# Softmax of a gated cross-attention layer: the shift by the maximum moves from VectorE into ScalarE's exponential

**Trace summary.** The page is one execution under the profiler, slowest core; times in us unless marked ns, Lnnn a source line. Parts: engine busy times, 40 slices in busy tenths (PEclk is TensorE's granted clock), DMA queues, the critical chain, the costliest instruction groups (busy, mean ns, idle before and its releaser), DMA issues.

```text
span 1110.4 us, 21818 instructions
## 1 busy us (share of the span) xinstructions
PE 1059.3 (95%) x7632; PEld 629.3 (57%) x7632; DVE 915.5 (82%) x1653; ACT 486.6 (44%) x837; POOL 456.0 (41%) x594
## 2 busy tenths in 40 slices
PE   3799999999999978899999999999999999999998
PEld 3777878787878743344444444444444444444444
DVE  6788888888888867888888878888888887888867
ACT  5456666666666634333333433333333343333221
POOL 4457676767676733223323322322332332233120
PEclk9899999999999999999999999999999999999999
DMA  6111111111111000322332232232223223223213
GB/s 207 40 41 55 40 54 41 53 42 55 49 45 42 25 1 19 62 64 45 62 63 54 45 71 64 45 71 64 45 60 63 57 45 71 64 45 71 64 37 81
DMA packets 144209, 61.68 MB, mean 56 GB/s; under 512 B 128283, under 2 KB 130587, under 8 KB 144181
## 3 DMA queue, kind: packets, MB, share of 16 engines
q1 hardware_dynamic: 143461, 61.22, 22.8%
q10 hardware_dynamic: 720, 0.09, 0.1%
HBM read 21.71 MB, written 8.39 MB: 27 GB/s over the span
## 4 chain that ended last, share of the span: by engine, by line
PE 59%; DVE 1%; ACT 1%; POOL 1%; issue 0%; DMA 0%; SPq 0%; ACTq 0%; POOLq 0%; DVEq 0%
PE down_ps L1527 20%; PE gate_ps L1504 19%; PE up_ps L1504 19%; PE late_ps L1544 1%; DMA hTl<-h_l 0%; DVE h_neg L1343 0%; ACT squares L1189 0%; ACT z L1195 0%; DVE z_x L1299 0%; DVE h_x L1337 0%; POOL f_rstd L1133 0%; ACT h_h L1224 0%; ACT row L1185 0%; DVE z_amax L1285 0%; SPq L1087 0%
## 5 line engine op out<-in xcount | busy, mean ns | idle before, releaser
L1146 POOL TENSOR_TENSOR h_q<-h_neg,h_nscale 128x768 f32<-128x768 f32 (+1 forms) x62 | 99.9, 1611 | 323.6 <-DVE h_neg L1343 323.6
L1504 PE MATMUL gate_ps<-Fh,zTh 128*128 128x512 f16 (+1 forms) x384 | 139.5, 363 | 3.5 <-ACT silu L1212 2.3
L1504 PE MATMUL up_ps<-Fh,zTh 128*128 128x512 f16 (+1 forms) x384 | 139.5, 363 | 2.3 <-DVE h L1320 2.3
L1504 PE MATMUL up_ps<-Fl,zTh 128*128 128x512 f16 (+1 forms) x384 | 139.5, 363 | 0.0
L1504 PE MATMUL gate_ps<-Fl,zTh 128*128 128x512 f16 (+1 forms) x384 | 139.4, 363 | 0.0
L1504 PE MATMUL up_ps<-Fh,zTl 128*128 128x512 f16 (+1 forms) x384 | 139.4, 363 | 0.0
L1504 PE MATMUL gate_ps<-Fh,zTl 128*128 128x512 f16 (+1 forms) x384 | 139.3, 363 | 0.0
L1320 DVE SCALAR_TENSOR_TENSOR h<-up_ps,silu 128x512 f32<-128x512 f32 (+1 forms) x96 | 62.0, 646 | 88.3 <-PE up_ps L1504 87.4
L1527 PE MATMUL down_ps<-Fh,hTh 128*128 128x512 f16 x341 | 129.9, 381 | 3.5 <-DMA hTl<-h_l 3.5
L1212 ACT ACTIVATE silu<-gate_ps 128x512 f32<-128x512 f32 (+1 forms) x96 | 53.5, 558 | 178.5 <-PE gate_ps L1504 178.4
L1527 PE MATMUL down_ps<-Fl,hTh 128*128 128x512 f16 x341 | 129.8, 381 | 0.0
(11 more groups left out here) (213 smaller groups left out, 2728.0 us busy)
## 6 DMA issues: line engine op xcount, KB each, us to landing
w_raw<-in_units SPq DMA_DIRECT2D x33, 256.0 KB, 2.8
X<-in_x SPq DMA_DIRECT2D x32, 256.0 KB, 2.7
out_x<-X SPq DMA_DIRECT2D x32, 256.0 KB, 2.3
X<-in_Wk SPq DMA_DIRECT2D x2, 512.0 KB, 8.3
X<-in_Wq SPq DMA_DIRECT2D x2, 512.0 KB, 9.6
X<-in_Wv SPq DMA_DIRECT2D x1, 1024.0 KB, 10.7
X<-in_Wo SPq DMA_DIRECT2D x1, 1024.0 KB, 11.0
hTh<-h_h SPq DMA_TRANSPOSE x34, 3.6
```

The source lines that it names most:

```text
L1146: nc.gpsimd.tensor_tensor(blocks(h_q[:, halves[i]]), blocks(h_neg[:, halves[i]]), block_scalars(h_nscale[:, half_blocks[i]], half_blocks[i ...
L1504: last = nc.tensor.matmul(dst[:, 0:width(c)].rearrange("p (u n) -> p u n", n=P), x[:, a, at], w[:, units + first:units + first + count, k, :],
```

**Starting point.**

- median of three runs: 1112.1 us
- the profiled execution, its own time: 1112.26 us
- its span in the trace: 1110.4 us
- TensorE matmul (PE) busy: 1059.3 us, 95%
- VectorE (DVE) busy: 915.5 us, 82%
- ScalarE (ACT) busy: 486.6 us, 44%
- GpSimd (POOL) busy: 456.0 us, 41%
- granted TensorE clock, mean: 0.991

**Reference program.**

```python
q = shape(H @ Wq, Lq) * dph ** (-0.5)
k = shape(T @ Wk, Lkv)
v = shape(T @ Wv, Lkv)
scores = jnp.einsum('bhqd,bhkd->bhqk', q, k)
...
attn = jax.nn.softmax(scores.astype(jnp.float32), axis=-1).astype(scores.dtype)
out = jnp.einsum('bhqk,bhkd->bhqd', attn, v)
...
x = x + jnp.tanh(g_xattn[0]) * attention(_layernorm(x), ctx_1024, mask, Wq, Wk, Wv, Wo)
x = x + jnp.tanh(g_ffn[0]) * ffn(_layernorm(x), w_gate, w_up, w_down)
```

**Patch.** ScalarE now reads the scores from PSUM, one head of 77 columns at a time, with that head's bias per row as an operand of the exponential: eight activations a half, sixteen a tile, in the place of two of 616 columns. Since the scale is applied before the bias, VectorE multiplies the eight negated maxima by the same scale. TensorE may overwrite the score banks only after the exponentials have been taken.

```diff
-        neg_max = sb("neg_max", [P, 2, 8])
+        neg_max, exp_bias = sb("neg_max", [P, 2, 8]), sb("exp_bias", [P, 2, 8])
...
             def exp(t, h):
-                act.wait_ge(shifted, 2 * t + h + 1)
-                e = E[:, h, 0:HALF_KEYS]
-                nc.scalar.activation(e, e, ACT.Exp, scale=1 / (Q_SCALE * K_SCALE)).then_inc(exped, 1)
+                act.wait_ge(bias_done, 2 * t + h + 1)
+                wait_past(act, pT_ps, 2 * t + h - 1)
+                for n in range(8):
+                    last = nc.scalar.activation(E[:, h, n * KEYS:(n + 1) * KEYS], score_ps[:, n // 4, n % 4 * KEYS:(n % 4 + 1) * KEYS],
+                                                ACT.Exp, bias=exp_bias[:, h, n:n + 1], scale=1 / (Q_SCALE * K_SCALE))
+                last.then_inc(exped, 1)
...
-            def softmax_shift(t, h):
-                s, m = half_scores(h)
+            def softmax_bias(t, h):
                 dve.wait_ge(max_done, 2 * t + h + 1)
-                wait_past(dve, pT_ps, 2 * t + h - 1)
-                nc.vector.tensor_tensor(E[:, h, 0:HALF_KEYS].rearrange("p (g n k) -> p g n k", g=2, k=KEYS), s,
-                                        m.unsqueeze(3).broadcast_to([P, 2, 4, KEYS]), ALU.add).then_inc(shifted, 1)
+                wait_past(dve, exped, 2 * t + h - 1)
+                nc.vector.tensor_scalar(exp_bias[:, h, :], neg_max[:, h, :], 1 / (Q_SCALE * K_SCALE), None, ALU.mult).then_inc(bias_done, 1)
...
             def score(t, a, h, b):
                 pe.wait_ge(q_lo, t + 1)
-                wait_past(pe, shifted, 2 * t + h)
+                wait_past(pe, exped, 2 * t + h)
```

More of the change, by code:

```diff
@@ L225, in attention @@
         q_ps, q_hi, q_lo = sem("q_ps"), sem("q_hi"), sem("q_lo")
-        scores, max_done, shifted, exped = sem("scores"), sem("max_done"), sem("shifted"), sem("exped")
+        scores, max_done, bias_done, exped = sem("scores"), sem("max_done"), sem("bias_done"), sem("exped")
         pT_ps, pT_hi, pT_lo = sem("pT_ps"), sem("pT_hi"), sem("pT_lo")
@@ L731, in step @@
                 softmax_max(t, 0)
-                softmax_shift(t, 0)
+                softmax_bias(t, 0)
                 if not first:
@@ L751, in step @@
                     x_low(t + 2, slot(a, X_JOB))
-                softmax_shift(t, 1)
+                softmax_bias(t, 1)
                 p_low(t, 0)
```

**Predicted.** It took TensorE, nearly always busy in attention and waiting twice a tile on the exponentials, as the bound. Longer ScalarE chains add about 1.3 us a tile, times 31, 40 us: 1152 us, between 1122 and 1182.

**After the run.** The kernel now needs 4.7% more time.

The changed kernel takes 1163.9 us (1163.45 to 1164.48), 4.7% more than before: the ratio is 1.0473, with a 95% interval of 1.0457 to 1.0488. The forecast was 1152 us, between 1122 and 1182. The profiled execution has a span of 1161.7 us, against 1110.4.

What follows compares the result with a forecast made beforehand.

Steps and rivals of the forecast that it cites:

- the sum: Attention stage: both chains' delays together about 1.3 us a tile, times 31, 40 us more; nothing after that stage changes.
- The bound: Attention stage: TensorE nearly always busy, waiting at two places a tile that both hang on the exponentials; second wait 0.27 us.
- The step that failed: VectorE, each tile: loses two shifts of 0.79 us, gains two tiny multiplications, off the path except for the head start.
- head start: First half of a tile: without VectorE's shift the first exponential can start at about 203.35 instead of 204.00.
- ScalarE's term: Eight exponentials a half at an estimated 0.26 us each, 2.1 us, where one exponential held ScalarE 0.62 us.
- The two chains: Per tile: first half's exponentials end 0.7 us later; second half's add at most 1.3 us, about 0.6 if VectorE's queue moves up.
- The way to the other side: Exponentials overlap, 0.14 us each, 1.2 us a half; TensorE's waits shrink some 0.3 us a tile; about 1102 us; faster: chance 0.06.

**Why the direction was right, and one step of the sum was wrong.**

The main cause of the measured slowdown of 52 us is that two additions lengthen the chain from a head's maximum to its transposed exponentials, which had no slack to give. One is the bias operand of ScalarE's exponentials: without it (the shift is then left out of what is computed), and with all else kept, the kernel took 1124.7 us instead of 1163.9. The other is the wait of VectorE's tiny bias multiplication for GpSimd: with the maxima in PSUM, so that it does not wait, the kernel took 1140.0 us. With both taken away it took 1112.8 us, 0.13% above the kernel before. Since their sizes depend on each other, they cannot be split exactly: the operand is worth 39 us with the wait and 27 us without it, the wait 24 us with the operand and 12 us without it.

The cut into eight instructions is not free either, but the shift that leaves the chain pays for it. With the shift of 0.79 us kept, and the exponential cut into eight without an operand, the kernel took 1146.1 us, 35 us more than before. The third part of the change, that TensorE may overwrite the score banks only after the exponentials, costs nothing: it stands in the kernel that took 1112.8 us too, and in the changed kernel TensorE has no wait for it between 120 and 400 us.

**The bound was read rightly in the main, and one wait too strongly.** The forecast said that TensorE is nearly always busy in the attention stage, and waits at two places that both hang on the exponentials. Both waits grew, from 0.25 to 0.62 us at the transpose of x, and from 0.27 to 1.47 us of idle weight load at the transpose of the second half. Between two weight transposes a tile went from 11.07 to 12.64 us, and 1.57 x 32 = 50 us. But the second was no wait of the matmuls before the change. Only the weight load was idle for 0.27 us, and it cost nothing: with the operand and the bias wait taken away that idle time was gone, and a tile still took 11.07 us. After the change the matmuls wait 0.98 us.

**The step that failed** is the one that said VectorE "gains two tiny multiplications. That is off the path except for the head start it gives". The one of the second half took 0.92 to 0.99 us for 8 elements a row in three tiles, and ScalarE waited 0.94 to 1.01 us for it. It started 0.30 to 0.37 us after a subtraction of GpSimd, and ended within 0.03 us of its end in each of the three. Read from PSUM, at the same place in VectorE's order and beside the same running subtraction, its mean fell from 565 to 161 ns. The traces show the wait and what it ends with, not the ports. The Trainium skill, "SBUF — State Buffer", section "Who interferes with whom", says that VectorE in a two-port mode, which `tensor_scalar` can enter, and GpSimd take a shared pair of SBUF ports as an exclusive lock for a whole instruction, and the other is fully blocked; the Trainium skill, "VectorE: DVE Perf Modes", section "Why PSUM operands drop a tier", says that a PSUM operand rules that mode out. By that rule the wait goes away with the maxima in PSUM, and the two kernels that have them there agree, with 161 ns in both. The warning was in the trace of the kernel before: ahead of the steady loop, a `tensor_scalar` of 32 elements took 1.04 us beside a GpSimd operation, where its median is 0.18 us:

```profile
34.68 1.06 POOL L330 TENSOR_TENSOR w_q<-w_x,w_out 128x512 f32<-128x512 f32 x1
34.73 1.04 DVE L636 TENSOR_SCALAR w_scale<-w_amax 128x32 f32<-128x32 f32 x1
```

**ScalarE's term was too large.** The forecast put 0.26 us on each exponential and 2.1 us on eight. They took 1.84 us, and one started every 0.22 us. The operand accounts for 0.09 us of each step (0.216 less 0.123 without it), and for 78 ns of each duration (341 less 263). The Trainium skill, "ScalarE: Activation LUTs", section "What ACT_TABLE_LOAD costs", gives about 93 ns for each per-row pointer operand and about 280 ns + 0.833 ns a column for an activation with one as bias, so 344 ns by estimate for 77 columns. This trace agrees on the duration, with 341 ns, and comes near on the operand, with 78 ns.

**The two chains.** The first was to end 0.7 us later. Its exponentials started 0.68 to 0.77 us earlier within the tile and took 1.84 us, not 2.1, so that they ended 0.35 to 0.44 us later, and the transpose of x came 0.37 us later. The second was to add about 0.6 us, and added 1.14 us (the second half's transpose came 1.51 us later in all), of which the 0.75 us by which the bias was longer than a free one is the larger part. The errors went opposite ways. So it is partly luck that the forecast of 1.3 us a tile and 1152 us lay near the measured 1.57 us and 1163.9 us.

**The way to the other side** needed exponentials that hold ScalarE only 0.14 us each. Without the bias operand they did, at 0.12 us, and the kernel then took 1124.7 us with the bias wait and 1112.8 us without, but not the 1102 us of that case. That case had TensorE's two waits shrink, and they could not. The second had no matmul waiting. The one at the transpose of x stayed at 0.24 to 0.25 us, since the query copy then comes to wait for TensorE's own projection (with one exponential a half, 24 times between 120 and 400 us, 10.8 us in all). A still shorter chain brought next to nothing for the same reason: with one exponential a half and no bias in it, the kernel took 1109.7 us (ratio 0.9988, 0.9977 to 0.9999).

**What to carry to other kernels.**

Cutting one ScalarE activation into several is priced by the step from one to the next, not by its duration, and an operand per row raises that step (here from 0.12 to 0.22 us), so price it with its operands. A tiny operation put on the path between two engines is not small if it can be blocked: look at what GpSimd does at that time, and at rows of the same operation that are much longer than their median, before calling it free. Work taken off an engine that TensorE does not wait for is worth only the head start it gives to the chain that TensorE does wait for. And before counting on a wait to shrink, look whether the matmuls wait or only the weight load, and whether what they wait for hangs on TensorE itself: such a wait can grow at once and yet give nothing back.

**What the runs showed of the hardware that was not expected.**

- A `tensor_scalar` of 128x8 float32 from SBUF to SBUF took 0.17 us alone and 0.92 to 0.99 us when GpSimd's `tensor_tensor` was already running, in each of three tiles; from PSUM to SBUF it took 0.16 us at the same place. VectorE's float32 operations of 616 columns with PSUM input (the maximum and the shift of the kernel before) took 0.79 to 0.80 us in all 64 halves, beside GpSimd too.
- Eight exponentials of 77 columns without a bias operand took 1.12 us read from PSUM and 1.37 us read from SBUF, at nearly the same duration of one (263 and 254 ns). So the steps were 0.12 and 0.16 us (in two different kernels): durations alone don't tell how activations overlap.
